# A shared row of m carried over in SBUF by GpSimd

**Profiler page.** One profiled execution on the slowest core, in us unless ns is written; L12 is line 12 of the kernel. 1 busy time (PEld: TensorE's weight loads), 2 busy tenths in 40 slices (PEclk: granted clock), 3 DMA queues, 4 the chain that ended last, 5 costly groups with the idle time before them and its releaser, 6 DMA issues.

```text
span 1728.3 us, 143083 instructions
## 1 busy us (share of the span) xinstructions
PE 1594.2 (92%) x58896; PEld 1222.7 (71%) x58896; DVE 1453.5 (84%) x3052; ACT 1508.0 (87%) x2613; POOL 565.5 (33%) x1054
## 2 busy tenths in 40 slices
PE   6798999999999987999999999999999999999992
PEld 6798999999999975566666666666666666666661
DVE  1688888888888864799999999999999999999994
ACT  2699999999999967899999999999999999999993
POOL 0000000000000000355555554555555655555555
PEclk8899999999999989999999999999999999999995
DMA  6599999999999974799999999999999999999996
GB/s 201 185 292 282 282 296 281 290 285 280 296 283 290 285 200 122 225 310 306 312 306 314 311 307 294 325 304 314 313 308 292 327 307 310 311 306 317 309 289 145
DMA packets 310480, 488.59 MB, mean 283 GB/s; under 512 B 36521, under 2 KB 242345, under 8 KB 310441
## 3 DMA queue, kind: packets, MB, share of 16 engines
q1 hardware_dynamic: 260232, 351.54, 69.4%
q0 software_dynamic: 50208, 136.52, 21.8%
HBM read 317.25 MB, written 170.66 MB: 282 GB/s over the span
## 4 chain that ended last, share of the span: by engine, by line
PE 77%; DMA 12%; issue 5%; SPq 3%; ACT 2%; DVE 0%; POOL 0%; POOLq 0%; DVEq 0%; ACTq 0%
PE banks L657 15%; PE banks L670 13%; PE banks L511 12%; DMA y<-in_x_dram 12%; PE banks L640 10%; PE banks L702 9%; PE banks L685 8%; PE banks L522 8%; SPq L334 1%; SPq L366 1%; SPq L350 1%; ACT y L851 0%; ACT y_sq L847 0%; PE banks L614 0%; PE banks L597 0%
## 5 line engine op out<-in xcount | busy, mean ns | idle before, releaser
L461 POOL DMA_DIRECT2D out_dram<-z x1038 | 559.2, 540 | 460.9 <-DVE z L1025 161.5
L511 PE MATMUL banks<-bands,y 64*64 64x70 f32 x16384 | 479.4, 224 | 52.7 <-DMA y<-in_x_dram 31.9
L511 PEld LDWEIGHTS banks<-bands,y 64*64 64x64 f32 x16384 | 455.0, 135 | 66.2 <-issue 65.2
L522 PE MATMUL banks<-sums,x_rows 64*64 64x70 f32 x16384 | 491.7, 224 | 9.7 <-issue 9.1
L522 PEld LDWEIGHTS banks<-sums,x_rows 64*64 64x64 f32 x16384 | 462.3, 134 | 13.2 <-issue 9.9
L851 ACT ACTIVATE y<-banks,b_scaled,lnw_col 128x512 f32<-128x512 f32 x520 | 415.0, 798 | 0.0
L1082 DVE TENSOR_TENSOR z<-banks,y 128x512 f32<-128x512 f32 x520 | 334.5, 685 | 79.5 <-PE banks L702 26.6
L847 ACT ACTIVATE y_sq<-banks,b_cent 128x512 f32<-128x512 f32 x520 | 365.8, 703 | 6.1 <-PE banks L670 5.7
L640 PEld LDWEIGHTS banks<-w_cent,m_rows 64*64 64x64 f32 x10400 | 222.6, 135 | 165.4 <-issue 158.1
L841 ACT ACTIVATE q_sb<-banks,row_w 128x320 f32<-128x320 f32 x520 | 250.0, 541 | 87.4 <-PE banks L640 83.9
L657 PE MATMUL banks<-x_rows,w_cent 64*64 64x512 f32 x2080 | 296.3, 616 | 10.8 <-issue 4.6
(11 more groups left out here) (40 smaller groups left out, 1273.1 us busy)
## 6 DMA issues: line engine op xcount, KB each, us to landing
x_rows<-in_x_dram SPq DMA_DIRECT2D x520, 256.0 KB, 5.4
out_dram<-z POOLq DMA_DIRECT2D x1038, 128.0 KB
y<-in_x_dram SPq DMA_DIRECT2D x256, 512.0 KB, 5.5
m_scratch<-m_out SPq DMA_DIRECT2D x128, 259.0 KB, 5.1
m_rows<-m_scratch SPq DMA_DIRECT2D x130, 194.2 KB, 4.5
m_rows<-m_scratch SPq DMA_DIRECT2D x130, 129.5 KB, 4.8
y<-in_x_dram SPq DMA_DIRECT2D x8, 192.0 KB
sums<-in_bands_dram SPq DMA_DIRECT2D x1, 536.0 KB, 9.8
```

The lines of the kernel that those rows point to most:

```text
L461: pool.dma_start(out[b, :, bass.ds(low + g, 1), :].rearrange("c h w -> c (h w)"), z[g * C:(g + 1) * C, u if r >= 0 else 1 - u, t, :]).then ...
L511: last = nc.tensor.matmul(h_bank(q)[HB * c:HB * c + HB, :, HB * k + at:HB * k + at + n], x_in[rows, s, k, P * q + HB * c:P * q + HB * c + HB],
L522: last = nc.tensor.matmul(w_bank(v)[HB * c:HB * c + HB, :, HB * (k // 2) + at:HB * (k // 2) + at + QW], hfilt[rows, s % 2, q, 1 - f, P * b ...
```

**Old kernel.**

| | before |
|---|---|
| time, median of 3 runs | 1732.44 us (1725.59 to 1732.89) |
| profiled execution, its own time | 1729.95 us |
| span of the profiled execution | 1728.3 us |
| granted TensorE clock, mean | 0.978 |
| busy over the span: PE, DVE, ACT, POOL | 92%, 84%, 87%, 33% |
| 820 to 1700 us: PE busy, DMA busy share, granted clock | 849.70 of 880.00 us, 0.97, 1.00 |
| PE busy tenths, first three slices (of 40) | 6, 7, 9 |
| granted clock in tenths, first three slices | 8, 8, 9 |

**Task.**

```python
aW, dW = dwt(x, axis=-1)
u_LH = dwt(aW, axis=-2)[1]
u_HL = dwt(dW, axis=-2)[0]
gm = sqrt(u_LH ** 2 + u_HL ** 2 + 1e-08)
g = 1 / (1 + gm ** 2 / K ** 2)
u_k = x + up(g * u_LH) + up(g * u_HL)          # up: linear resize to 512 x 512
y = einsum('bchw,oc->bohw', u_k, conv_w) + conv_b
t = (y - mean_c(y)) / sqrt(var_c(y) + eps) * ln_w + ln_b
out = relu(t)
```

**Patch.** The row of m that one step shares with the next is copied within SBUF by GpSimd, from the third slot to the first, and the load of the next step leaves it out. The load waits for the copy, and so does the first mix of the batch. GpSimd makes the copies between its stores: the one for step n + 3, batch 0, after the fourth pair of stores of step n (tile 5's), the one for batch 1 after the eighth (tile 7's). The copies for steps 1 and 2 are made at the start.

```diff
+        carried = [sem(f"carried{b}") for b in range(B)]
+        carry_seen = sem("carry_seen")
...
                 for odd in range(2):
-                    n = 2 if odd else 3
-                    src = of_batch[:, bass.ds(RG * step + odd, n, step=2), :]
-                    sp.dma_start(m_rows[odd * C:(odd + 1) * C, b, 0:n], src).then_inc(mr_landed[b], 16)
+                    at = 0 if odd or (isinstance(step, int) and step == 0) else 1
+                    n = 2 if odd else 3 - at
+                    if at:
+                        sp.wait_ge(carried[b], step)
+                    src = of_batch[:, bass.ds(RG * step + 2 * at + odd, n, step=2), :]
+                    sp.dma_start(m_rows[odd * C:(odd + 1) * C, b, at:at + n], src).then_inc(mr_landed[b], 16)
...
         def _(pool):
+            def carry(step, b):
+
+                pool.wait_ge(mr_landed[b], 32 * step)
+                pool.wait_ge(mixed, GPS * step - GPS + GPS // B * b + 1)
+                pool.sem_inc(carry_seen, 1)
+                nc.gpsimd.tensor_copy(m_rows[0:C, b, 0, :], m_rows[0:C, b, 2, :]).then_inc(carried[b], 1)
+
+            carry(1, 0)
+            carry(1, 1)
+            carry(2, 0)
             for i in range(NTAIL):
+                if i == 1:
+                    carry(2, 1)
...
-            def step(n, u, last=False):
+            def step(n, u, last=False, carries=True):
                 for j in range(TPS):
                     store_z(n, u, j, last)
+                    if carries and j % RG == RG - 1:
+                        carry(n + 3, j // RG)
 
             step(0, 0)
             step(1, 1)
-            with pool.Fori(1, TRIPS) as p:
+            with pool.Fori(1, TRIPS - 1) as p:
                 for u in range(2):
                     step(2 * p + u, u)
-            step(STEPS - 1, 0, last=True)
+            for u in range(2):
+                step(2 * TRIPS - 2 + u, u, carries=False)
+            step(STEPS - 1, 0, last=True, carries=False)
...
                 if r == 0:
                     pe.wait_ge(mr_landed[b], 32 * n + 32)
+                    if not (isinstance(n, int) and n == 0):
+                        pe.wait_ge(carried[b], n)
```

**Effect.** Slower: a run takes 37.7% more time than it did.

| | before | after |
|---|---|---|
| time, median | 1731.39 us (1725.59 to 1732.89, 4 runs) | 2379.08 us (2365.3 to 2393.51, 4 runs) |
| ratio, 95% interval | | 1.3769 (1.3681 to 1.3858) |
| span of the profiled execution | 1728.3 us | 2387.4 us |
| TensorE busy in it / rest of the span | 1594.2 / 134.1 us | 1776.3 / 611.1 us |
| granted TensorE clock, mean | 0.978 | 0.836 |

The span grew by 659.1 us: 477.0 us in which TensorE stands still, and 182.1 us in which it works, on the same 58,896 matmuls. The forecast was 2240 us, range 2130 to 2370: the right way, nearly the right idle time, and a range that the median misses by 9 us.

A forecast was written before the change was run, and what follows sets the result against it. The prediction took TensorE to set the pace where the change acts. From 1732 us it added 527 us of stalls and took off 25 us, giving 2234 us; it predicted 2240 us, range 2130 to 2370.

The forecast's parts named there:

- the load had about 5 us to spare: Load of m for batch 0: issued at 1206.31, landing in 4.5 to 4.8 us, read by the mix at 1216.95.
- the copy would come too late for it in each step: GpSimd's copy follows tile 5's stores, out at 1219.46; the load then issues near 1220.6, after the mix's old start, 1216.95.
- The loop's stall: TensorE waits at the mix for m landing near 1225.5 instead of starting at 1216.95: 8.5 us a step, 527 us in 62.
- from the last store's end to the mix: Stores out at 1219.46, load issued near 1220.6, its second half 0.7 us later, landing near 1225.5.
- a term for which the forecast had no row: Dispatch, copy and release on GpSimd, between the last store and the load's issue: 1.1 us, an estimate.
- 25 us would come back in slots that no longer wait for VectorE: TensorE's slots after the stall no longer wait for VectorE, giving back about 0.4 us a step, 25 us.
- The forecast sum for the loop alone: The loop through TensorE, VectorE, GpSimd and DMA: 527 us of stalls less 25 us, added to 1732 us.
- a way upwards: Idle TensorE could lose granted clock, as in the page's first slices (0.8); no time was given for it.

**Why the prediction was wrong by its size and right in its cause.**

The main cause of the outcome is the place of the copy in GpSimd's order. It comes after the stores of tiles that TensorE itself has to spread first, two slots before the mix that needs the load. So each step runs through a loop: spread, relu, five stores, copy, load of m, mix, and in TensorE's order the next spread. In the changed kernel, 2379.08 us long, TensorE stood still for 504.6 us waiting for that load, 8.1 us in each of 62 steps. Two runs show it from both sides. With the copy moved one step earlier in GpSimd's order and all else kept, the time was 1753.93 us, 1.0080 (1.0042 to 1.0119) of the kernel before. With nothing copied and all rows loaded as before, but the load waiting at the same place in GpSimd's order, it was 2331.19 us (one execution).

- That the load had about 5 us to spare, and that the copy would come too late for it in each step: right.
- The loop's stall, forecast as 8.5 us a step: 8.1 us measured. Within it the parts were off one way: from the last store's end to the mix 6.0 us were forecast and 4.9 measured in one step of the trace. By the forecast's own terms it would have been 6.3 to 6.6 (1.1 to the issue, 0.7 to its second half, 4.5 to 4.8 to land). From the last store's end to the load's issue, a term for which the forecast had no row, 0.6 us passed, not 1.1, and a load landed in 3.4 us (median), not 4.5 to 4.8; with all five rows loaded in the run without a copy it was 3.8 and 3.7 us, so most of that does not come from the smaller load; the transfer engines were less busy (0.64 and 0.68 of the time for 0.97), which may be the reason.
- That 25 us would come back in slots that no longer wait for VectorE: the size was right, the reason is not what the trace shows. TensorE's idle time apart from the wait for m fell by 27.6 us (134.1 to 611.1 - 504.6 = 106.5), but its idle time that ended with VectorE's normalised tiles stayed at 10.7 us (10.8 before); most of the fall, 19.2 us, was idle time before the mixes.
- The forecast sum for the loop alone was 502 us (527 of stalls less 25). With both side effects removed, by matmuls that keep TensorE busy in the stall and by x loads issued ahead of the blocked load of m, the kernel took 2216.80 us, 487 us over the kernel before. This term was right. It also comes out of the steps: the way from spread to mix grew from 5.45 to 13.25 us (mean of 60 steps), and 62 times 7.80 is 484 us.
- The step that failed is that the sum ends with the loop and puts what follows from each stall at nothing. The first thing that follows is that TensorE loses granted clock; it was named as a way upwards, and left out of the sum. Behind the stalls TensorE ran at 0.50 of full speed (1.2 GHz of 2.4) for a while; in the second stage the clock averaged 0.78 where it had been 1.00, and TensorE's busy time rose by 182.1 us.
- The second thing that follows, and that the sum left at nothing as well, is that the loads of x, which SyncE issues only after the blocked load of m, come late too; this was not seen at all. Keeping TensorE busy through the stall restored the clock (0.966), but the time fell only to 2332.43 us, since TensorE now stood idle for 93.4 us before the convolution, mostly for x. Issuing the x loads of the first batch ahead of the blocked load gained nothing while the clock was low (2407.12 us). Both at once took 162 us off: TensorE's way from the mix to the next spread, 13.17 us on average in the changed kernel, was 12.20 us with TensorE kept busy and 10.41 with both, where one step of the kernel before had 10.27. The two delays lie beside each other, the longer one counts, and removing one alone uncovers the other. Their joint 162 us covers the 139 us by which 2240 fell short of 2379.

On the slow clock the Trainium skill agrees (TensorE: Matmul & The Clock Gate, section "HAM oscillation — how this bites in real kernels"): it describes a loop in which each wait for a transfer lets the clock drop, so that each next group of matmuls begins slow. The trace shows that: of the 63 mixes that waited for a load of m in the second stage, 62 took 1.34 or 1.35 us; in the run where TensorE was kept busy, 58 of 62 took 0.81.

The Trainium skill (PSUM — Partial Sum Buffer, section "Engine vs sequencer instructions") says that GpSimd's queue is strictly first in, first out. The trace agrees: in one step of the changed kernel the copy starts at 1528.86 us, when the five stores ahead of it are out (1527.06 + 1.81), though the row that it copies had landed by 1506.79, when the mix that reads the same load began.

That the saved traffic brought nothing is plain from the run with the copy one step earlier: 8.5 MB less moved (480.1 for 488.6), and a time no better than before, since the load had not been waited for.

What stays open: where the 0.8% goes that is left when the copy is made one step earlier, and why the kernel with x loaded first at the low clock was, if anything, slower.

**What to carry to other kernels.**

Before an engine with a long ordered queue is given a small task, look up in the trace what stands ahead of it there and what releases that; if the chain leads back to the engine that will wait, the delay recurs in every step, and one step earlier in the queue can decide between 1.38 and 1.01 times the old duration, as it did here. A stall that recurs has followers which belong in the sum: the clock of the work behind it, and all transfers issued behind the blocked one. Followers that overlap show only when they are removed together.

**What the runs showed of the hardware.**

The lower clock cost 182 us of TensorE's busy time. Keeping TensorE busy in the stalls gave 147 us of that back, but only 47 us of the kernel's time, as the slow matmuls had filled a wait for x that would have been there anyway. Stalls of equal length (7.80 and 7.75 us) were followed by slow stretches of different length: after the one the clock was still at 0.50 over 5 us later (1512 to 1515, the mix having begun at 1506.79), after the other it was back at 1.00 within 3.2 us (at 1537, after 1533.81). The way from that mix to the next spread took 14.18 us in the first case and 11.65 in the second, and in 60 steps it took 11.4 to 12.3 or 13.8 to 14.2 us, nothing between. And added matmuls on TensorE that compute nothing of use, 386.0 us of them, made the kernel faster (2332.43 for 2379.08 us).
